# Two chunks of layer 1 used half a slab later in a DLRM tower kernel on one core

## The chip, the cores and the metric

The kernel runs on one core of one Trainium2 chip. The metric is the device time in microseconds (us) of one execution; lower is better. The core has a matrix engine (TensorE, PE in the profile; its weight loads are PEld), three engines for elementwise work (VectorE or DVE, ScalarE or ACT, GpSimd or POOL) and SyncE (SP), which here only starts transfers. Each engine runs its own instructions strictly in the order written and waits at semaphores.

## What is computed

39 embedding tables are looked up for a batch of 2048; each row has 16 numbers. Two layers of a compressed interaction network follow, then three dense layers:

```python
e = stack([tbl_f[ids[:, f]] for f in range(39)], axis=1)      # (2048, 39, 16)
x1 = relu(einsum('bhd,bmd,shm->bsd', e, e, W1) + b1)          # layer 1, s = 128
x2 = relu(einsum('bhd,bmd,shm->bsd', x1, e, W2) + b2)         # layer 2, s = 128
p1 = x1.sum(-1); p2 = x2.sum(-1)
h = relu(concat([p1, p2, dense_ctx]) @ W_top1 + b_top1)
h = relu(h @ W_top2 + b_top2)
y = h @ W_top3
```

All is in float32. For most products the kernel gets that precision from three matmuls on high and low parts: high by high, low by high, high by low.

## The kernel before

**Tiles, quarters, slabs, groups.** The batch is worked in 16 tiles of 128. A tile has four quarters q = 0 to 3, each of four of the 16 embedding dimensions; a quarter has four slabs d = 0 to 3, one dimension each, and a slab ten groups g = 0 to 9 of four fields (group 9 has three). Tile 0 and tile 15 are written out straight, tiles 1 to 14 are one hardware loop. The place of any work is a tuple (d, g) or (q, d, g): it is done right behind that group, on each engine's own list.

**Layer 2** fills the groups. For one group TensorE does three matmuls of 512 columns (L1210 to L1212) into one of five banks of PSUM (`parts`), so it can be five groups ahead of whoever empties the banks. Groups 0, 2, 4, 5, 7, 8 are emptied by ScalarE (L775), which scales each 128-column part by a field's value, the first three groups into `lanes`, the others into `scaled`. Groups 1, 3, 6, 9 are emptied by VectorE (L1059, L1065), which scales and adds, 15 instructions a slab. GpSimd starts, after each slab, a DMA that adds `scaled` to `lanes` (L597, the halves) and for the slab before one that adds a part of `lanes` to another (L604). Before group 5 ScalarE waits for the halves of two slabs before. Each quarter VectorE then folds the lanes in steps: steps 0 to 3 fold one slab each (L940; 1, 2, 3 in the next quarter), steps 4 to 7 add lanes of all four slabs (L945), step 8 applies relu into `relu_sum` (L950, L953). Every step waits for the one before (`fold_step`). Once per tile `relu_sum` is summed into p2 (L967, L970).

**Layer 1** of the coming quarter is strewn between those groups. Its products of field pairs are six chunks of 128 rows: VectorE multiplies two spread copies of the fields into `pairs` (L887). Chunks 2 to 5 are split into a high part by ScalarE (L671) and a low part by VectorE (L894), and TensorE uses them with three matmuls (L1169 to L1171). Chunks 0 and 1 are used whole (L1174). The pairs left over, `rest`, are made once per tile (L901), split (L680, L910) and copied by SyncE to where TensorE reads them (L504 to L506, used at L1157). All is summed in one bank, `x1_sum`, which ScalarE and VectorE take at (2, 7) and (2, 9) of the quarter (L688, L919, L924 or L929). A table entry `(d, g): (lead, c)` says that chunk c of the quarter `lead` ahead is worked there; two quarters ahead means the pair's other buffer. A chunk may only be made when TensorE has used the one before it in the same buffer.

**Fields of the next tile.** GpSimd gathers them row by row (L568). ScalarE copies them (L740, at `FIELDS_AT`), TensorE turns them (L1139, `TURN_AT`), ScalarE keeps the turned ones (L663, L664, `KEEP_AT`), and SyncE writes them to DRAM (L433 on), loads what rest needs (L373, L375) and spreads them for the chunks (L465, L468, L380, L386). In tile 0 all this stands one quarter later, as the gathers come later. SyncE's list within a tile is: spread for quarter 3, its rest copies, wait until all is read, write the next tile's fields, load rest, and then for quarters 0, 1, 2 of the next tile a spread and three rest copies. A spread waits until the pairs that use its buffer are made (L462), rest copies wait until the low part of rest is made (L500).

## Time and profile before

| | us |
|---|---|
| median of 3 runs | 2319.71 (2317.35 to 2329.16) |
| the profiled execution | 2319.44 |
| its span in the trace | 2317.4 |
| TensorE, weight loads, VectorE, ScalarE, GpSimd busy | 92%, 73%, 84%, 82%, 56% |

The span is what the trace covers; 2 us lie around it. The busy shares are of the span. TensorE's matmuls overlap, so its share is not that of its peak. The granted TensorE clock was full on average but for a few stretches.

### The profile page before, as it was taken

How to read it: one execution, taken by the hardware profiler on the slowest of the kernel's cores; microseconds unless marked ns; L12 is line 12 of the kernel's file. 1: busy time of each engine (PE TensorE's matmuls, PEld its weight loads, DVE VectorE, ACT ScalarE, POOL GpSimd, SP SyncE). 2: the span in 40 equal slices, each digit the busy share in tenths (PEclk: the TensorE clock that was granted, in tenths of full speed). 3: DMA queues.
4: the chain of work that ended last, by engine and by line, in shares of the span. 5: the costliest groups of instructions: out<-in, count | busy, mean ns of one | idle time of the engine just before them, and what ended most of it. 6: DMA issues, size and time to landing. Idle time of an engine off the chain costs nothing.

```text
span 2317.4 us, 45285 instructions
## 1 busy us (share of the span) xinstructions
PE 2135.4 (92%) x9089; PEld 1682.7 (73%) x9089; DVE 1954.6 (84%) x5325; ACT 1890.8 (82%) x6628; POOL 1287.1 (56%) x1198
## 2 busy tenths in 40 slices
PE   0788999999999999999999999999999999998998
PEld 0576777777777777777777777777777777776775
DVE  1678888889898888988898898889889888987983
ACT  1677888888898888888888888888888888887894
POOL 7567474656646464664646466464656646464220
PEclk9999999999999999999999999999999999999999
DMA  3778888988988898888889888988988898897680
GB/s 98 159 141 185 184 166 184 184 167 181 186 180 162 184 189 165 179 184 185 164 181 188 166 179 178 189 166 180 187 171 174 175 191 169 179 187 155 125 149 5
DMA packets 173740, 389.43 MB, mean 168 GB/s; under 512 B 32305, under 2 KB 57953, under 8 KB 173361
## 3 DMA queue, kind: packets, MB, share of 16 engines
q0 software_dynamic: 94944, 273.94, 65.4%
q1 hardware_dynamic: 78160, 112.92, 16.2%
q14 instruction: 187, 1.53, 0.2%
q10 hardware_dynamic: 434, 0.79, 0.1%
q8 instruction: 15, 0.25, 0.0%
HBM read 99.03 MB, written 7.35 MB: 46 GB/s over the span
## 4 chain that ended last, share of the span: by engine, by line
PE 74%; DVE 14%; issue 7%; POOL 2%; DMA 2%; DVEq 1%; ACT 1%; SPq 0%; POOLq 0%; ACTq 0%
PE parts L1210 20%; PE parts L1212 19%; PE parts L1211 19%; DVE lanes L1065 7%; PE x_sum L1174 5%; PE x_sum L1169 2%; PE x_sum L1170 2%; PE x_sum L1171 2%; DVE folded L945 2%; POOL rows L568 2%; DVE pairs L887 2%; DVE p_sum L924 1%; PE x_sum L1157 1%; DVEq L1064 1%; DMA lanes<-lanes 1%
## 5 line engine op out<-in xcount | busy, mean ns | idle before, releaser
L1065 DVE SCALAR_TENSOR_TENSOR lanes<-parts,act_fields,lanes 128x128 f32<-128x128 f32 x3328 | 951.5, 342 | 179.8 <-PE parts L1212 172.3
L1210 PE MATMUL parts<-w_high,x_high 128*128 128x512 f32 (+1 forms) x2560 | 1052.0, 411 | 44.2 <-DVE lanes L1065 30.2
L775 ACT ACTIVATE lanes<-parts,act_fields 128x128 f32<-128x128 f32 x3072 | 857.4, 411 | 226.3 <-PE parts L1212 222.4
L1212 PE MATMUL parts<-w_high,x_low 128*128 128x512 f32 (+1 forms) x2560 | 990.4, 387 | 2.7 <-issue 2.7
L1211 PE MATMUL parts<-w_low,x_high 128*128 128x512 f32 (+1 forms) x2560 | 987.3, 386 | 0.0
L775 ACT ACTIVATE scaled<-parts,act_fields 128x128 f32<-128x128 f32 x3072 | 871.8, 386 | 91.3 <-PE parts L1212 81.6
L568 POOL DMA_INDIRECT rows<-tbl,idx x663 | 803.0, 1211 | 202.5 <-issue 199.2
L597 POOL DMA_DIRECT2D lanes<-scaled x256 | 243.0, 949 | 697.2 <-ACT scaled L775 619.9
L1210 PEld LDWEIGHTS parts<-w_high,x_high 128*128 128x128 f32 x2560 | 482.1, 188 | 191.8 <-DVE lanes L1065 75.4
L1211 PEld LDWEIGHTS parts<-w_low,x_high 128*128 128x128 f32 x2560 | 482.4, 188 | 116.1 <-issue 30.5
L1212 PEld LDWEIGHTS parts<-w_high,x_low 128*128 128x128 f32 x2560 | 481.6, 188 | 101.6 <-issue 3.1
L604 POOL DMA_DIRECT2D lanes<-lanes x256 | 283.6, 1108 | 68.8 <-DMA lanes<-scaled 54.6
L887 DVE TENSOR_TENSOR pairs<-one,other 128x512 f32<-128x512 f32 x384 | 260.9, 680 | 7.4 <-DMA one<-spread_from 4.1
L940 DVE TENSOR_TENSOR folded<-lanes 128x640 f32<-128x640 f32 x256 | 209.4, 818 | 25.4 <-DVE relu_sum L953 9.2
L1174 PE MATMUL x_sum<-pairs,w 128*128 128x512 f32 x256 | 137.5, 619 | 62.2 <-DVE pairs L887 62.2
L945 DVE TENSOR_TENSOR folded<-folded 128x512 f32<-128x512 f32 x256 | 175.9, 687 | 4.5
L671 ACT ACTIVATE pairs_high<-pairs 128x512 fp32r<-128x512 f32 x256 | 166.6, 651 | 14.4 <-DVE pairs L887 14.1
L894 DVE TENSOR_TENSOR pairs_low<-pairs,pairs_high 128x512 fp32r<-128x512 f32 x256 | 174.2, 681 | 3.8 <-ACT pairs_high L671 3.7
L1065 DVE SCALAR_TENSOR_TENSOR lanes<-parts,act_fields,b_rows 128x128 f32<-128x128 f32 x256 | 88.1, 344 | 39.7 <-PE parts L1212 39.7
L1169 PE MATMUL x_sum<-pairs_high,w_high 128*128 128x512 f32 x256 | 101.2, 395 | 14.6 <-DVE pairs_low L894 14.6
L1174 PEld LDWEIGHTS x_sum<-pairs,w 128*128 128x128 f32 x256 | 43.6, 189 | 94.0 <-DVE pairs L887 82.0
L1170 PE MATMUL x_sum<-pairs_high,w_low 128*128 128x512 f32 x256 | 100.6, 393 | 0.0
(118 smaller groups left out, 893.4 us busy)
## 6 DMA issues: line engine op xcount, KB each, us to landing
lanes<-scaled POOLq DMA_DIRECT2D x256, 768.0 KB, 7.6
lanes<-lanes POOLq DMA_DIRECT2D x256, 256.0 KB, 7.6
other<-spread_from SPq DMA_DIRECT2D x189, 234.0 KB
one<-spread_from SPq DMA_DIRECT2D x128, 234.0 KB
rows<-tbl,idx POOLq DMA_INDIRECT x663, 2.3
rest<-rest_high SPq DMA_DIRECT2D x126, 64.0 KB
other<-spread_from SPq DMA_DIRECT2D x63, 66.0 KB
rest<-rest_low SPq DMA_DIRECT2D x63, 64.0 KB
```

The lines of the kernel that those rows point to most:

```text
L568: nc.gpsimd.indirect_dma_start(out=rows[:, f, :], out_offset=None, in_=tables[f], in_offset=bass.IndirectOffsetOnAxis(ap=rows_of[:, f:f + ...
L597: nc.gpsimd.dma_start(lanes[:, d, 0:HALF], scaled[:, d % 2, :], accum_op=ALU.add).then_inc(halves_added[d], 16)
L604: nc.gpsimd.dma_start(lanes[:, d, HALF - MORE:HALF], lanes[:, d, 0:MORE], accum_op=ALU.add).then_inc(more_added[d], 16)
L775: last_one = nc.scalar.activation(into, parts[:, g % BANKS, S2 * j:S2 * (j + 1)], ACT.Copy, scale=act_fields[:, m, i:i + 1])
L887: nc.vector.tensor_tensor(out=pairs[0:k, c, :], in0=one[0:k, q % 2, i, :], in1=other[0:k, q % 2, j, :], op=ALU.mult).then_inc(pairs_made, 1)
L940: nc.vector.tensor_tensor(out=folded[:, d, :], in0=lanes[:, d, MORE:MORE + FOLDED * S2], in1=lanes[:, d, MORE + FOLDED * S2:LANES * S2], o ...
L945: nc.vector.tensor_tensor(out=folded[:, :, S2 * into:S2 * (into + 1)], in0=folded[:, :, S2 * into:S2 * (into + 1)], in1=folded[:, :, S2 * ...
L1065: nc.vector.scalar_tensor_tensor(out=into, in0=part, scalar=scale, in1=into if made else b2_rows[:], op0=ALU.mult, op1=ALU.add).then_inc(t ...
L1174: nc.tensor.matmul(x1_sum[:], w1[0:k, c, :], pairs[0:k, c, :], start=begins, stop=False).then_inc(pairs_used, 1)
L1210: nc.tensor.matmul(into, high, w2_high[:, w], start=True, stop=False)
L1211: nc.tensor.matmul(into, high, w2_low[:, w], start=False, stop=False)
L1212: nc.tensor.matmul(into, low, w2_high[:, w], start=False, stop=True).then_inc(parts_made, 1)
```

## The change

It moves work between places in the lists; no instruction is added or taken away.

- TensorE uses chunk 0 after (0, 6) and not (0, 0), chunk 1 after (1, 1) and not (0, 4) (`USE_AT`). VectorE makes chunk 0 after (3, 9) and not (3, 6), two quarters ahead, and chunk 1 after (0, 1), one quarter ahead, and not (3, 9). Chunk 3 is made after (0, 6) now and not at (0, 3), chunk 2 after (0, 3) and not (0, 1). The high parts of chunks 2 and 3 go from (0, 4) and (0, 7) to (0, 7) and (1, 0), the low parts from (0, 6) and (0, 9) to (0, 9) and (1, 1).
- Fold steps 6 and 7, 8 and 0, which stood in two pairs after (3, 1) and (3, 3), stand one by one after (2, 9), (3, 1), (3, 3) and (3, 6).
- The sum of p2 goes from (0, 3, 9) to (1, 1, 9), the low part of rest from (1, 3, 9) to (2, 1, 9).
- In tile 0, the copy of the second tile's fields goes from (1, 2, 4) to (1, 3, 4), the turn from (1, 3, 2) to (2, 0, 2), the keeping from (1, 3, 4) to (2, 0, 4), and the work on rest from (2, 2, 1), (2, 2, 5), (2, 3, 1) to (2, 2, 6), (2, 3, 0), (2, 3, 3). In the other tiles these places stay.

```diff
-FIELDS_AT = (2, 4)
-TURN_AT = (3, 2)
-KEEP_AT = (3, 4)
+FIELDS_AT = (0, 2, 4)
+TURN_AT = (0, 3, 2)
+KEEP_AT = (0, 3, 4)
+FIRST_FIELDS_AT = (1, 3, 4)
+FIRST_TURN_AT = (2, 0, 2)
+FIRST_KEEP_AT = (2, 0, 4)
 LATER_AT = (1, 4)
 SOONER_AT = (1, 4)
 USE_ORDER = [0, 1, 2, 3, CHUNKS, 4, 5]
-PAIRS_AT = {(3, 6): (2, 0), (3, 9): (2, 1), (0, 1): (1, 2), (0, 3): (1, 3), (1, 1): (1, 4), (1, 3): (1, 5)}
-USE_AT = {(0, 0): (1, 0), (0, 4): (1, 1), (1, 4): (1, 2), (1, 6): (1, 3), (1, 8): (1, CHUNKS),
+PAIRS_AT = {(3, 9): (2, 0), (0, 1): (1, 1), (0, 3): (1, 2), (0, 6): (1, 3), (1, 1): (1, 4), (1, 3): (1, 5)}
+USE_AT = {(0, 6): (1, 0), (1, 1): (1, 1), (1, 4): (1, 2), (1, 6): (1, 3), (1, 8): (1, CHUNKS),
           (2, 2): (1, 4), (2, 5): (1, 5)}
-HIGH_AT = {(0, 4): (1, 2), (0, 7): (1, 3), (1, 5): (1, 4), (1, 7): (1, 5)}
-LOW_AT = {(0, 6): (1, 2), (0, 9): (1, 3), (1, 6): (1, 4), (1, 9): (1, 5)}
+HIGH_AT = {(0, 7): (1, 2), (1, 0): (1, 3), (1, 5): (1, 4), (1, 7): (1, 5)}
+LOW_AT = {(0, 9): (1, 2), (1, 1): (1, 3), (1, 6): (1, 4), (1, 9): (1, 5)}
 REST_AT = (1, 2, 1)
 REST_HIGH_AT = (1, 2, 5)
-REST_LOW_AT = (1, 3, 9)
-FIRST_REST_AT = (2, 2, 1)
-FIRST_REST_HIGH_AT = (2, 2, 5)
-FIRST_REST_LOW_AT = (2, 3, 1)
+REST_LOW_AT = (2, 1, 9)
+FIRST_REST_AT = (2, 2, 6)
+FIRST_REST_HIGH_AT = (2, 3, 0)
+FIRST_REST_LOW_AT = (2, 3, 3)
...
-FOLD_AT = {(0, 3): [1], (1, 3): [2], (2, 3): [3], (2, 6): [4, 5], (3, 1): [6, 7], (3, 3): [8, 0]}
+FOLD_AT = {(0, 3): [1], (1, 3): [2], (2, 3): [3], (2, 6): [4, 5], (2, 9): [6], (3, 1): [7],
+           (3, 3): [8], (3, 6): [0]}
 P1_AT = (0, 9)
-P2_AT = (3, 9)
+P2_AT = (1, 1, 9)
...
-                            if (d, g) == FIELDS_AT and q == (1 if first else 0) and not last:
+                            if (q, d, g) == (FIRST_FIELDS_AT if first else FIELDS_AT) and not last:
                                 copy_fields(t + 1)
...
-                            if (d, g) == P2_AT and q == 0 and not first:
+                            if (q, d, g) == P2_AT and not first:
                                 keep_p2(t - 1)
```

The conditions for the turn and the keeping are changed in the same way as that for the copy.

## Rows read from the trace of the kernel before

**Rows 1.** The page: the chain that ended last, by engine.

```profile
PE 74%; DVE 14%; issue 7%; POOL 2%; DMA 2%; DVEq 1%; ACT 1%; SPq 0%; POOLq 0%; ACTq 0%
```

**Rows 2.** Waits, whole run: who waited <- for whom: us in total, times, longest.

```profile
DVE lanes L1065 <- PE parts L1212: 212.0, 303, 3.6
...
PE x_sum L1174 <- DVE pairs L887: 62.2, 60, 1.9
...
PE parts L1210 <- DVE lanes L1065: 30.2, 49, 1.3
```

**Rows 3.** Timeline of TensorE: start, us, line, tiles, count, [idle before <- releaser].

```profile
1000.17 0.39 PE L1212 MATMUL parts<-w_high,x_low 128*128 128x512 f32 x1
1001.62 1.13 PE L1174 MATMUL x_sum<-pairs,w 128*128 128x512 f32 x2 [1.07 <-DVE pairs L887]
...
1032.11 0.50 PE L1210 MATMUL parts<-w_high,x_high 128*128 128x512 f32 x1 [0.60 <-DVE lanes L1065]
...
1033.45 0.39 PE L1210 MATMUL parts<-w_high,x_high 128*128 128x512 f32 x1
1033.68 0.40 PE L1211 MATMUL parts<-w_low,x_high 128*128 128x512 f32 x1
...
1035.37 1.12 PE L1174 MATMUL x_sum<-pairs,w 128*128 128x512 f32 x2 [1.06 <-DVE pairs L887]
```

**Rows 4.** Timeline of VectorE, the same quarter, slab 3.

```profile
1028.57 0.34 DVE L1065 SCALAR_TENSOR_TENSOR lanes<-parts,act_fields,b_rows 128x128 f32<-128x128 f32 x1
...
1029.61 1.41 DVE L945 TENSOR_TENSOR folded<-folded 128x512 f32<-128x512 f32 x2
1030.94 1.11 DVE L1065 SCALAR_TENSOR_TENSOR lanes<-parts,act_fields,lanes 128x128 f32<-128x128 f32 x4
1031.97 0.68 DVE L953 SCALAR_TENSOR_TENSOR relu_sum<-folded,relu_sum 128x512 f32<-128x512 f32 x1
1032.86 0.83 DVE L940 TENSOR_TENSOR folded<-lanes 128x640 f32<-128x640 f32 x1 [0.21 <-DVE relu_sum L953]
...
1034.64 0.68 DVE L887 TENSOR_TENSOR pairs<-one,other 128x512 f32<-128x512 f32 x1
```

**Rows 5.** Waits of SyncE's DMA queue, whole run.

```profile
SPq L500 <- DVE rest_low L910: 191.3, 15, 13.9
```

**Rows 6.** Timelines, tiles 0 and 1; last a window's busy times, clock and DMA.

```profile
111.33 1.02 PE L1174 MATMUL x_sum<-pairs,w 128*128 128x512 f32 x2
...
140.15 0.72 ACT L740 ACTIVATE fields<-rows 128x624 f32<-128x624 f32 x1 [7.31 <-DMA rows<-tbl,idx]
...
150.74 0.40 SPq L433 DMA_DIRECT2D spread_from<-fields_t  x1
...
152.66 1.02 PE L1174 MATMUL x_sum<-pairs,w 128*128 128x512 f32 x2
...
173.35 0.69 DVE L901 TENSOR_TENSOR rest_pairs<-rest_pairs,rest_other 128x512 f32<-128x512 f32 x1 [1.91 <-DMA rest_other<-spread_from]
...
187.37 1.10 PE L1174 MATMUL x_sum<-pairs,w 128*128 128x512 f32 x2 [1.00 <-DVE pairs L887]
...
224.33 2.08 PE L1174 MATMUL x_sum<-pairs,w 128*128 128x512 f32 x2 [1.88 <-DVE pairs L887]
...
260.64 1.13 PE L1174 MATMUL x_sum<-pairs,w 128*128 128x512 f32 x2 [1.09 <-DVE pairs L887]
...
130.00:145.00 15.00, 8.62 (x33) 6.86 (x32) 6.51 (x18) 6.88 (x26) 7.33 (x8) 0.86 0.42 77
```

**Rows 7.** Timelines of ScalarE and GpSimd: the accumulating DMAs and who needs them.

```profile
220.29 3.20 ACT L775 ACTIVATE scaled<-parts,act_fields 128x128 f32<-128x128 f32 x12 [3.99 <-DMA lanes<-scaled]
...
1028.08 0.97 POOL L597 DMA_DIRECT2D lanes<-scaled  x1 [2.44 <-ACT scaled L775]
...
1036.37 0.87 POOL L604 DMA_DIRECT2D lanes<-lanes  x1 [0.53 <-DMA lanes<-scaled]
...
1040.86 1.14 ACT L775 ACTIVATE scaled<-parts,act_fields 128x128 f32<-128x128 f32 x4
```

More of the change, by code:

```diff
@@ L801, in tile @@
                                 copy_act_fields(0)
-                            if (d, g) == KEEP_AT and q == (1 if first else 0) and not last:
+                            if (q, d, g) == (FIRST_KEEP_AT if first else KEEP_AT) and not last:
                                 keep_fields_t(t + 1, second=first)
@@ L1219, in tile @@
                                               nth=1 if first and q + lead == 1 else None)
-                            if (d, g) == TURN_AT and q == (1 if first else 0) and not last:
+                            if (q, d, g) == (FIRST_TURN_AT if first else TURN_AT) and not last:
                                 turn_fields(t + 1)
```

## The prediction

> **What bounds the kernel now.** I read the chain of work that ended last first, then the waits of the whole run, then the timeline of one ordinary quarter on each engine. A place is written (d, g): slab d of a quarter and group g in it; a quarter in front where it matters. The chain is 74% TensorE, with 14% VectorE in between [rows 1], so TensorE's idle time is what can be won. It has two repeating stalls and some single ones. The waits name the first: TensorE waited 60 times, 62.2 us in all, for a product of chunk pairs made by VectorE (L1174 <- L887); the second is the wait for VectorE's terms, 30.2 us [rows 2].
>
> In the timeline they are easy to see. Matmuls of 512 columns follow each other every 0.23 us (1033.45 and 1033.68 [rows 3]). The last matmul of group (0, 0) begins at 1000.17, the next one, chunk 0, only at 1001.62: 1.45 instead of 0.23, so **1.22 us lost** [rows 3]. Chunk 0 of the following quarter comes at 1035.37, so a quarter takes 33.75 us [rows 3]. The other stall stands before (3, 8): matmul at 1032.11 after 0.60 idle [rows 3], released by the terms of (3, 3), which VectorE began at 1030.94 and which last 1.11 [rows 4].
>
> Why chunk 0 is late is seen on VectorE in the same quarter. After (3, 1), begun 1028.57, come folds 6 and 7 (1.41), then (3, 3) at 1030.94, then the relu fold (0.68) and, after 0.21 of waiting for it, fold 0 (0.83), then (3, 6), and only at 1034.64 the product of chunk 0 [rows 4]. TensorE, which may be five groups ahead, wants it at 1034.15, 0.70 after the slab's start at 1033.45 [rows 3].
>
> **Part 1: chunks 0 and 1 half a slab later.** TensorE now uses chunk 0 after (0, 6) and chunk 1 after (1, 1); VectorE makes them after (3, 9) and after (0, 1) of the next quarter. Replay the same quarter with the durations of the rows. VectorE after the split of x1 is at 1028.57. Fold 6 now comes first: a step of a pair that takes 1.33 from start to start (1029.61 to 1030.94), 0.67 each. So fold 6 until 1029.24, (3, 1) with 1.04 until 1030.28, fold 7 until 1030.95, (3, 3) until 1031.98: the same instant as before (1031.97), so TensorE's (3, 8) still begins at about 1032.1 and **the second stall stays as it is**. What is new is that (3, 1) ends 0.67 later, at 1030.28 and not 1029.61. TensorE wants its bank for (3, 6) at about 1029.95 (three groups of 0.70 before the break at 1032.11 less its idle): it waits some 0.4 there and, as (3, 8) is fixed by (3, 3), that much less at (3, 8). Splitting one stall in two costs a restart; between 0 and 0.1 us a quarter, I take 0.05.
>
> Next, the relu fold until 1032.58, (3, 6) (no wait for the relu fold now, since a group of terms lies between the dependent steps, which hides the 0.21) until 1033.62, fold 0 (0.74) until 1034.36, (3, 9) (0.78) until 1035.14, chunk 0 until 1035.74. TensorE without the stall reaches its new place after (0, 6) at 1033.45 + 7 x 0.69 = 1038.3. So chunk 0 is ready 2.5 us ahead. Chunk 1 is ready after (0, 1), about 1037.4, and used 4 us later still. The wait goes wholly, and nothing of the kind takes its place: chunks 2 and 3 are made at the places of (0, 3) and (0, 6), used after (1, 4) and (1, 6), over 4 us later. The copies of high parts that ScalarE makes for them go from (0, 4), (0, 7) to (0, 7), (1, 0), one group before the low parts; this is the tightest new pair, 0.4 us of slack by the same replay, and VectorE there has spare time before slab 2, so I cost it at nothing, 0.3 us a quarter if it is gone.
>
> The bound below: 60 x 1.22 = **73 us**; minus 60 x 0.05 = 3 for the split stall: **70 us**. Could it be more? TensorE also pays up to 0.1 us of slower restart around each break, so up to 79.
>
> **Part 2: the sum of p2 and rest_low.** The sum of p2 (two short VectorE instructions) goes from (0, 3, 9) to (1, 1, 9), rest_low from (1, 3, 9) to (2, 1, 9), once per tile each. They leave slab 3, where VectorE is behind, for slab 1. VectorE as a whole still has 212.0 us of waiting for TensorE's terms, 3.3 a quarter [rows 2], and the replay puts it behind slab 1 and in slab 2. So nothing on the path either way, gain 0 to 0.7 a tile, I take 0. But rest_low holds up SyncE's queue: the copies of rest for the next tile's quarter 0 wait for it, 191.3 us in 15 waits already now [rows 5], and behind them stand the spread for quarter 1, its copies, and the spread for quarter 2. They now start some two slabs (16 us) later, and the spread for quarter 1 about 4 to 5 us later than its other wait would let it. Its first reader is chunk 0 of quarter 1 at (3, 3, 9), over a quarter and a half away; the copies' reader, (3, 1, 8), a quarter away. Hidden.
>
> **Part 3: the first tile.** ScalarE comes to the copy of the second tile's fields after (1, 2, 4) and waits 7.3 us for the last gathered row, until 140.15 [rows 6]. GpSimd's gathers set that instant, and they are not moved. The copy is now one slab later. ScalarE stood at 132.84, a slab takes about 8 us, so it arrives at about 140.5: the wait goes. Quarter 1 took 111.33 to 152.66 = 41.33 us [rows 6]; it has no chunk 0 wait, so without the fields' wait it should take an ordinary quarter less its 1.22, 32.5. The 8.8 us are more than the wait of 7.3, as the granted clock fell after the break: 0.86 of full speed on average in 130 to 145 us [rows 6], which with the two levels of 2.4 and 1.2 GHz is some 4 us at the lower. The turn (five transposes, 0.7) only changes its quarter. What is late next is the chain behind the turn: fields written at 150.74, the rest loads, VectorE's product of rest at 173.35 after a DMA wait of 1.91 [rows 6]. By the replay TensorE turns at about 145.5 and the write starts near 148.5, so the data land near 171, while VectorE comes to its new place (2, 2, 6) at about 168: a wait of 0 to 4 us instead of 1.9. I take 1 us more. Net **-8**, bounds -4 and -10.
>
> **The sum.** 2319.44 for the profiled execution (the median of three is 2319.71, so no correction): 2319.4 - 70 - 8 = 2241; with a fraction of the restart cost back, **2240**.
>
> **What is shortened: the slack of the accumulating DMAs.** ScalarE, before its scaled group (d, 5), waits until the halves of two slabs before have landed. For slab 2's halves the distance shrinks: GpSimd issued them at 1028.08, they had landed by 1036.37, ScalarE wanted them at 1040.86: 4.5 us spare [rows 7]. In the new order the stall of 1.2, the chunk before that group (0.86, now behind it) and a high copy (0.5) go out of that distance: about 1.9 us spare. The landing will be no sooner, since the same bytes move in 0.965 of the time.
>
> Here the Trainium skill speaks against the change. DMA: Bandwidth & Descriptors, section SWDGE vs HWDGE vs iDMA, says that transfers issued by software on GpSimd and those of SyncE's queue use the same DMA engines, which take turns between the queues. By that rule SyncE's rest copies and spread, which now meet slab 2's halves in quarter 2, would lengthen just the landing whose slack shrinks. The trace agrees with the mechanism in the tile's edge at 220 us, where ScalarE waited 3.99 us for halves [rows 7]; whether it bites in ordinary tiles no row of before can show, and it is the second and third rival.
>
> **Rivals.** (1) VectorE's backlog: fold 6 ahead of (3, 1) is paid in full, 0.67 x 62 quarters = 41: 2281. For it: (3, 1) becomes late. Against: the replay has (3, 3) at the same time. (2) Halves land late mildly: 0.5 us a quarter, 62 x 0.5 = 31: 2271. (3) **Slower**: halves miss ScalarE's group (0, 5) and (3, 5) of quarter 3 to 0 in each tile by 4 us as at 220 us, and TensorE's clock falls. The price is in the quarters around that event: 187.37 to 224.33 and on to 260.64 [rows 6] are 36.96 + 36.31 against 2 x 33.75, so 5.8 us. Twice in each of 14 tiles: +162, giving 2402. It decides once halves need over about 12 us from issue where 8.3 were seen [rows 7]. Once per tile would be +81 and no change. (4) The change does not do what it says: another chunk, or a high part, is awaited in place of chunk 0 by the same 1.2 us. Only the first tile is won: 2311.
>
> **Numbers.** Forecast 0.64; rival 1 0.14; rival 2 0.10; rival 3 0.06 slower; rival 4 and the once-per-tile form of 3 together 0.06, no change. The forecast's own bounds, from 79 + 10 saved to 64 + 4, are 2230 to 2252. The range reaches to rivals 1 and 2: 2228 to 2284. Under 0.5% (11.6 us) a measurement of this kernel cannot tell a change from none; faster by more 0.88, within 0.06, slower 0.06.
>
> **What would show it.** Right: no wait of L1174 for L887 in ordinary quarters; quarters of 32.5 us; a tile of 130 and not 134.7; TensorE's waits for VectorE's terms at (3, 6) and (3, 8) that add up to what (3, 8) alone had; no 7.3 us wait of the fields' copy. Wrong: waits of ScalarE's scaled groups on landed halves in ordinary tiles (rivals 2, 3), granted clock under 1.00 there, or over 1.3 us of idle before L1210 per quarter (rival 1).

## The result, and the profile after

The changed kernel takes 2289.95 us (median of 4, 2287.91 to 2296.62); the kernel before, on the same chip, 2319.07. The ratio is 0.987 (0.984 to 0.991): faster by 29 us, where 79 were forecast, and outside the range of 2228 to 2284. The profiled execution took 2288.72, its span is 2286.7 where it was 2317.4.

First the engines' busy times and the chain that ended last, from the page of the kernel after (busy us, share of the span, instructions; then shares of the chain by engine and line):

```profile
PE 2143.4 (94%) x9089; PEld 1681.7 (74%) x9089; DVE 1933.3 (85%) x5325; ACT 1903.9 (83%) x6628; POOL 1275.8 (56%) x1198
...
PE 56%; DMA 17%; DVE 9%; issue 6%; SPq 6%; ACT 3%; POOL 2%; DVEq 1%; ACTq 0%; POOLq 0%
PE parts L1214 16%; PE parts L1216 14%; PE parts L1215 14%; DMA rest_other<-spread_from 6%; DMA lanes<-lanes 5%; DVE lanes L1069 5%; PE x_sum L1178 3%; DMA other<-spread_from 2%; PE x_sum L1173 2%; PE x_sum L1175 2%; PE x_sum L1174 2%; SPq L377 2%; DMA spread_from<-fields_t 2%; POOL rows L572 2%; DVE folded L949 2%
```

(All lines of the code are four further down than before: L1210 is L1214, L901 is L905.) In the chain of before, VectorE had 14% and transfers 2% [rows 1]; now it is 9% and **17% transfers**, with the loads of rest and the adding of lanes by name. So something that was hidden is on the path. The waits of the whole run say where (columns as in [rows 2]):

```profile
DVE lanes L1069 <- PE parts L1216: 170.3, 205, 2.4
...
POOL lanes L608 <- DMA lanes<-scaled: 84.1, 57, 6.9
PE parts L1214 <- DVE lanes L1069: 60.8, 85, 3.4
...
DVE folded L944 <- DMA lanes<-lanes: 36.4, 18, 6.5
DVE rest_pairs L905 <- DMA rest_other<-spread_from: 34.5, 16, 4.0
```

The 62.2 us that TensorE waited for pairs [rows 2] are gone, with no row in their place. But its wait for VectorE's terms has doubled, from 30.2 to 60.8, and VectorE itself waits in 18 folds and in all 16 products of rest for transfers. In before those folds waited 7.0 us, 4 times.

What is the loss per place? I measured each quarter from the last matmul of chunk 2, behind (1, 4), to the same in the next quarter, which stands at the same place in both kernels. Means over tiles 2 to 14, in us:

| stretch | before | after | what lies in it |
|---|---|---|---|
| quarter 3 to 0 | 33.78 | 33.79 | the tile's edge |
| 0 to 1 | 33.76 | **32.26** | the turn of the next fields; before, also the sum of p2 |
| 1 to 2 | 33.47 | 33.77 | product of rest; before, also its low part; after, the sum of p2 |
| 2 to 3 | 33.74 | 33.31 | fold 1 of quarter 3; after, also the low part of rest |
| tile | 134.75 | 133.14 | |

The stretch 0 to 1 has neither a loop edge nor an awaited transfer in it; I call it clean. It is 1.50 us shorter than before, more than the 1.22 forecast. Only one quarter in four is clean. The others give back 1.53, 1.51 and 1.05, together **4.1 of the 5.7 us** that four clean quarters would win in a tile. What is left is 1.6 a tile, 20.9 us in these 13 tiles; the eight stretches before them bring 5.9 and the last three 3.6. That is 30.4 of the 30.7 us between the spans.

**Give-back one: the tile's edge.** VectorE after, around the start of a tile (start, us, line, tiles, count, [idle before]):

```profile
1020.38 0.69 DVE L891 TENSOR_TENSOR pairs<-one,other 128x512 f32<-128x512 f32 x1
1023.43 0.35 DVE L1069 SCALAR_TENSOR_TENSOR lanes<-parts,act_fields,b_rows 128x128 f32<-128x128 f32 x1 [2.36 <-PE parts L1216]
```

and TensorE in the same stretch:

```profile
1020.58 0.39 PE L1216 MATMUL parts<-w_high,x_low 128*128 128x512 f32 x1
...
1022.62 0.39 PE L1216 MATMUL parts<-w_high,x_low 128*128 128x512 f32 x1
1024.62 0.50 PE L1214 MATMUL parts<-w_high,x_high 128*128 128x512 f32 x1 [1.61 <-DVE lanes L1069]
```

The profile names TensorE as the releaser of VectorE's 2.36 us, but the group in question, (0, 1), was done at 1020.58 + 0.39 = 1020.97, when VectorE was still in its product. So the last 2.4 us are VectorE's own: here it turns in its hardware loop. Five groups on, TensorE waits 1.61 for the bank. Such pauses, 1.7 to 2.4 us, stand at all 13 edges between two turns of the loop. They were there before too; TensorE and VectorE of before at one of them:

```profile
1036.80 0.40 PE L1212 MATMUL parts<-w_high,x_low 128*128 128x512 f32 x1
```

```profile
1038.24 0.35 DVE L1065 SCALAR_TENSOR_TENSOR lanes<-parts,act_fields,b_rows 128x128 f32<-128x128 f32 x1 [1.54 <-PE parts L1212]
```

Group (0, 1) was done at 1037.20, VectorE came at 1038.24. There TensorE had itself lost 1.06 to chunk 0 [rows 3] just before, so it came to the bank later and the pause cost nothing.

**Give-back two: the loads of rest.** SyncE after, the first and the last of the eight loads and the spread that follows; then GpSimd's next halves, VectorE, whose product reads the loads, and TensorE:

```profile
1058.18 0.72 SPq L377 DMA_DIRECT2D rest_pairs<-spread_from  x1
...
1063.87 0.59 SPq L379 DMA_DIRECT2D rest_other<-spread_from  x1
1066.23 0.86 SPq L469 DMA_DIRECT2D one<-spread_from  x1
```

```profile
1062.76 0.97 POOL L601 DMA_DIRECT2D lanes<-scaled  x1 [1.05 <-ACT scaled L779]
```

```profile
1075.30 0.69 DVE L905 TENSOR_TENSOR rest_pairs<-rest_pairs,rest_other 128x512 f32<-128x512 f32 x1 [2.11 <-DMA rest_other<-spread_from]
```

```profile
1083.79 0.50 PE L1214 MATMUL parts<-w_high,x_high 128*128 128x512 f32 x1 [1.08 <-DVE lanes L1069]
```

The last load lands 11.4 us after it is started, and VectorE at (1, 2, 1) is there first, by 1.4 to 2.8 us in every tile of the loop. The same places before, the last load, the next halves and the product:

```profile
1077.78 0.59 SPq L375 DMA_DIRECT2D rest_other<-spread_from  x1
```

```profile
1079.28 0.97 POOL L597 DMA_DIRECT2D lanes<-scaled  x1 [3.21 <-ACT scaled L775]
```

```profile
1087.97 0.68 DVE L901 TENSOR_TENSOR rest_pairs<-rest_pairs,rest_other 128x512 f32<-128x512 f32 x1
```

There the product waits for nothing. How early the loads were is not in the waits, but it is in the trace, which records each instant at which the loads' semaphore rises; wherever a product waits in after, it starts 0.02 us behind the last of these events, so that event is the landing. In tiles 1 to 14 of before, the last one comes 4.3 to 5.7 us after the last load's start and 3.8 to 5.1 us ahead of the product; after, it comes 10.8 to 12.1 us after the last start and is what the product waits for. So VectorE did not come much sooner: **the same eight loads land some 6 us later**. What else changed beside them is where the next halves stand: before, GpSimd starts them 0.4 to 1.7 us behind the last load, after, 0.5 to 1.2 us ahead of it.

**Give-back three: fold 1 of quarter 3.** GpSimd starts the adding DMA, SyncE at the same time the late copies and the spread, and VectorE waits:

```profile
1114.38 1.28 POOL L608 DMA_DIRECT2D lanes<-lanes  x1
...
1124.01 0.87 POOL L608 DMA_DIRECT2D lanes<-lanes  x1 [2.20 <-DMA lanes<-scaled]
```

```profile
1107.62 1.55 SPq L469 DMA_DIRECT2D one<-spread_from  x1
...
1120.29 1.22 SPq L510 DMA_DIRECT2D rest<-rest_low  x1
```

```profile
1125.68 0.83 DVE L944 TENSOR_TENSOR folded<-lanes 128x640 f32<-128x640 f32 x1 [1.03 <-DMA lanes<-lanes]
```

The DMA of 1114.38 needs 11.3 us from its start to the fold, where 7.0 is the median of its kind.

### The profile page after: what moved, and what is told of

Read it like the earlier page. It is cut to its first block, busy times and chain, and to the rows that moved or that the text cites. A ratio compares the mean times of both kernels' runs of the same rounds, so it can differ in the third digit from the quotient of the medians.

```text
span 2286.7 us, 45285 instructions
## 1 busy us (share of the span) xinstructions
PE 2143.4 (94%) x9089; PEld 1681.7 (74%) x9089; DVE 1933.3 (85%) x5325; ACT 1903.9 (83%) x6628; POOL 1275.8 (56%) x1198
## 3 DMA queue, kind: packets, MB, share of 16 engines
q14 instruction: 187, 1.53, 0.2%
## 4 chain that ended last, share of the span: by engine, by line
PE 56%; DMA 17%; DVE 9%; issue 6%; SPq 6%; ACT 3%; POOL 2%; DVEq 1%; ACTq 0%; POOLq 0%
PE parts L1214 16%; PE parts L1216 14%; PE parts L1215 14%; DMA rest_other<-spread_from 6%; DMA lanes<-lanes 5%; DVE lanes L1069 5%; PE x_sum L1178 3%; DMA other<-spread_from 2%; PE x_sum L1173 2%; PE x_sum L1175 2%; PE x_sum L1174 2%; SPq L377 2%; DMA spread_from<-fields_t 2%; POOL rows L572 2%; DVE folded L949 2%
## 5 line engine op out<-in xcount | busy, mean ns | idle before, releaser
L1214 PE MATMUL parts<-w_high,x_high 128*128 128x512 f32 (+1 forms) x2560 | 1060.0, 414 | 67.7 <-DVE lanes L1069 60.8
L779 ACT ACTIVATE lanes<-parts,act_fields 128x128 f32<-128x128 f32 x3072 | 872.1, 406 | 122.2 <-PE parts L1216 114.9
L572 POOL DMA_INDIRECT rows<-tbl,idx x663 | 791.5, 1194 | 203.1 <-issue 199.5
L1214 PEld LDWEIGHTS parts<-w_high,x_high 128*128 128x128 f32 x2560 | 482.1, 188 | 249.2 <-DVE lanes L1069 125.7
L944 DVE TENSOR_TENSOR folded<-lanes 128x640 f32<-128x640 f32 x256 | 210.1, 821 | 38.2 <-DMA lanes<-lanes 36.4
L1178 PE MATMUL x_sum<-pairs,w 128*128 128x512 f32 x256 | 130.7, 592 | 0.0
L1175 PE MATMUL x_sum<-pairs_low,w_high 128*128 128x512 f32 x256 | 100.8, 394 | 0.0
```

The lines of the kernel that those rows point to most:

```text
L572: nc.gpsimd.indirect_dma_start(out=rows[:, f, :], out_offset=None, in_=tables[f], in_offset=bass.IndirectOffsetOnAxis(ap=rows_of[:, f:f + ...
L779: last_one = nc.scalar.activation(into, parts[:, g % BANKS, S2 * j:S2 * (j + 1)], ACT.Copy, scale=act_fields[:, m, i:i + 1])
L944: nc.vector.tensor_tensor(out=folded[:, d, :], in0=lanes[:, d, MORE:MORE + FOLDED * S2], in1=lanes[:, d, MORE + FOLDED * S2:LANES * S2], o ...
L1178: nc.tensor.matmul(x1_sum[:], w1[0:k, c, :], pairs[0:k, c, :], start=begins, stop=False).then_inc(pairs_used, 1)
L1214: nc.tensor.matmul(into, high, w2_high[:, w], start=True, stop=False)
```

## The experiments

All ratios are to the kernel before on the same chip, with the 95% interval; times in us are medians, each on the chip of its run.

**rest_low back, rest later, and both.** Two kernels undo or move one suspected cause each, from the kernel after; the third does both.

```diff
# low_back
-REST_LOW_AT = (2, 1, 9)
+REST_LOW_AT = (1, 3, 9)
# rest_later
-REST_AT = (1, 2, 1)
-REST_HIGH_AT = (1, 2, 5)
+REST_AT = (1, 2, 6)
+REST_HIGH_AT = (1, 3, 0)
```

> The changed kernel with one place put back: the low part of rest again at (1, 3, 9) and not (2, 1, 9). Theory (rest_low late makes SyncE send rest copies, a spread and more copies in one string while the halves of quarter 2 are moving, and fold 1 of quarter 3 waits 1.3 to 2.3 us for its DMA): that wait goes, the stretches between chunk 2 of quarters 2 and 3 fall from 33.1 to 33.9 us to about 32.5, and some 0.5 us come off the next; 14 tiles by 1 to 1.5 us make 14 to 20 us less, about 2270. Rival (VectorE's backlog in slab 3 is what costs, and rest_low there adds its 0.6 us): the stretch from quarter 1 to 2 grows by 0.6 and the whole is no faster than the changed kernel, 2290 to 2298.

> The changed kernel with the product of rest for the next tile at (1, 2, 6) and not (1, 2, 1), its high part at (1, 3, 0) and not (1, 2, 5), as in the first tile. Theory (VectorE waits 1.4 to 2.8 us at (1, 2, 1) for the rest loads, and TensorE then waits for VectorE): the loads land before the new place, 3.4 us later, the wait is gone, the stretch from quarter 1 to 2 falls from 33.2 to 34.5 us to about 32.4; 14 by 1.3 make 18 us less, about 2272. Rival (the 0.6 us of rest beside folds 4 and 5 add to VectorE's backlog ahead of slab 3): the wait goes but the stretch stays above 33.0 and less than 8 us are won.

> The changed kernel with both moves: the low part of rest at (1, 3, 9), the product of rest at (1, 2, 6) with its high part at (1, 3, 0). Theory (two separate costs of DMA timing): the gains add, 2290 less 14 to 20 less 18, about 2254, with only the stretch across the tile's edge still near 33.7. Rival (one cost only moves into the other, or VectorE's backlog takes it): less than 1.3 times the larger of the two single gains.

Measured: low_back 0.980 (0.977 to 0.983), 2272.1 us; rest_later 0.981 (0.978 to 0.984), 2273.4; both_moved 0.974 (0.971 to 0.977), 2258.8. Each takes away its own wait and leaves the other. Waits of low_back, then of rest_later:

```profile
DVE rest_pairs L905 <- DMA rest_other<-spread_from: 32.9, 16, 4.4
...
DVE folded L944 <- DMA lanes<-lanes: 12.5, 4, 5.1
```

```profile
DVE folded L944 <- DMA lanes<-lanes: 37.0, 24, 4.4
...
DVE rest_pairs L905 <- DMA rest_other<-spread_from: 6.2, 2, 4.2
```

The stretch 2 to 3 falls from 33.31 to 32.26 with the one, 1 to 2 from 33.77 to 32.86 with the other. In low_back the edge's stretch grows from 33.79 to 34.10. Both costs are shown, and they add: by the spans of the traces 14.6 and 14.8 us alone, 29.2 together; by the ratios 17, 15 and 30, each of these give or take some 10. In rest_later and both_moved 0.6 us is left in the stretch 1 to 2, with hardly a transfer waited for. In both_moved TensorE waits 0.84 us there for VectorE's terms in slab 3 of quarter 1, where all_three, below, has 0.24. That is the rival recorded for rest_later, in a mild form: at (1, 2, 6) the product of rest stands beside folds 4 and 5, and VectorE comes late to slab 3.

**rest_low late, from the kernel before.** Only `REST_LOW_AT = (2, 1, 9)`.

> The kernel before with the low part of rest alone moved from (1, 3, 9) to (2, 1, 9). Theory (the string of SyncE's DMAs that it makes costs only where the distance between halves and their readers is short, and here the wait for chunk 0 still pads every quarter): stretches stay at 33.75, 33.5, 33.75, ratio 0.999 to 1.001. Rival (the string costs by itself): fold 1 of quarter 3 waits for its DMA here too, the stretch from quarter 2 to 3 is 1 us longer, 14 us more, ratio 1.006.

Measured: 1.000 (0.998 to 1.002), tiles of 134.78. The same move that costs some 15 us in the changed kernel costs nothing in the kernel before. So a price of zero was right for the kernel in whose profile I read it. That the stall at chunk 0 is what gave the transfers their time is the likely reason; the run shows only that the cost needs the chunks' and folds' change beside it.

**The chunks alone, and with the folds,** from the kernel before: only `PAIRS_AT`, `USE_AT`, `HIGH_AT` and `LOW_AT`; then `FOLD_AT` as well.

> The kernel before with the chunks' places alone changed (products, uses, high and low parts of chunks 0 to 3); folds, sum of p2, low part of rest and the first tile stay. Theory (the wait for chunk 0 is worth about 1.45 us a quarter, the tile's edge gives back 1.5 a tile and the wait for the rest loads 1.3 a tile, the other edits win nothing): 60 by 1.45 less 14 by 2.8 is 48 us less than before, ratio 0.979. Rival (the new fold order is what lets VectorE keep up, so without it the second stall grows): less than 30 us, ratio above 0.987, and TensorE's idle before group (3, 8) over 1.0 us in all quarters.

> The kernel before with the chunks' places and the fold order changed. Theory (the stall of slab 3 is fixed by the terms of (3, 3) in either order): within 3 us of the chunks alone. Rival of the prediction (fold 6 ahead of group (3, 1) is paid in full, 0.67 us a quarter): 41 us slower than the chunks alone. Rival on the other side (spread folds are what wins): over 10 us faster than the chunks alone.

Measured: 0.991 (0.989 to 0.994), 2298.0 us, and 0.980 (0.977 to 0.982), 2271.8. **With the folds apart the kernel is 26 us faster**; I had given that nothing. In the traces 16 of these are in the tiles 2 to 14 (133.19 to 131.94 a tile), and those are the folds'. Some 7 more lie in the stretches before, where chunks_alone has one of 41.4 us with a late write of fields (below); that the folds have to do with it is not shown. The chunks and the folds are also 18 us faster than the whole change (2290), and no slower than low_back (0.980), which is the whole change with rest_low put back. So beyond chunks and folds the change wins nothing that shows: rest_low late loses, and the sum of p2 with the first tile's places is even. Why the folds matter is seen on VectorE in slab 3 of the chunks alone, and on TensorE beside it:

```profile
1024.42 0.68 DVE L953 SCALAR_TENSOR_TENSOR relu_sum<-folded,relu_sum 128x512 f32<-128x512 f32 x1
1025.31 0.83 DVE L940 TENSOR_TENSOR folded<-lanes 128x640 f32<-128x640 f32 x1 [0.21 <-DVE relu_sum L953]
1026.05 1.90 DVE L1065 SCALAR_TENSOR_TENSOR lanes<-parts,act_fields,lanes 128x128 f32<-128x128 f32 x7
```

```profile
1024.56 0.50 PE L1210 MATMUL parts<-w_high,x_high 128*128 128x512 f32 x1 [0.60 <-DVE lanes L1065]
...
1027.22 0.49 PE L1210 MATMUL parts<-w_high,x_high 128*128 128x512 f32 x1 [0.48 <-DVE lanes L1065]
...
1031.22 0.50 PE L1210 MATMUL parts<-w_high,x_high 128*128 128x512 f32 x1 [0.28 <-DVE lanes L1065]
```

The pair of steps 8 and 0 stands ahead of the terms of (3, 6) for 1.63 us (1024.42 to 1026.05). While TensorE waited for chunk 0 anyway, no one saw it. Without that wait, the terms of (3, 6) are the next thing TensorE is short of: 0.48 and 0.28 of new idle behind the old 0.60. The stretches 0 to 1 and 2 to 3 are 33.16 and 33.17 with the chunks alone, and 32.48 and 32.26 with the folds apart; the other two, with the edge and rest in them, are no shorter (34.06 and 33.14, where they were 33.93 and 32.93).

**VectorE's loop.** The second suspect at the edge: is the pause the loop's turn, or a late transfer? Two tiles a turn in the kernel after; the same in both_moved; then seven a turn in both_moved:

```diff
-            with nc.Fori(1, TILES - 1, engines=[dve.engine], hint_back_edge=True) as t:
+            with nc.Fori(1, TILES - 1, 2, engines=[dve.engine], hint_back_edge=True) as t:
                 tile(t)
+                tile(t + 1)
```

> The changed kernel with VectorE's hardware loop alone holding two tiles per turn, 7 turns and not 14; nothing else differs. Theory (at the loop's edge VectorE stands still 1.7 to 2.4 us before group (0, 1), which was beside TensorE's wait for chunk 0 before and is now TensorE's wait of up to 1.6 us): in every second tile VectorE's pause and TensorE's wait at (0, 6) vanish, the stretch from quarter 3 to 0 falls there from 33.8 to about 32.5, 7 by 1.3 make 9 us less, about 2281. Rival (the pause comes from what VectorE waits for there, the copied fields or TensorE's own loop edge): it stays in all tiles and the time stays within 2 us of 2290.

> The changed kernel with the low part of rest at (1, 3, 9), the product of rest at (1, 2, 6), its high part at (1, 3, 0), and VectorE's loop holding two tiles per turn. Theory (three separate costs): the kernel with both moves less 7 by 1.3, ratio to before 0.970, near 2247, stretches of 32.25, 32.25, 32.86, 32.26 us in every second tile. Rival (the second copy of the loop's body costs instruction fetches elsewhere): no faster than both moves, ratio 0.974 or more.

> The changed kernel with the low part of rest at (1, 3, 9), the product of rest at (1, 2, 6), its high part at (1, 3, 0), and VectorE's loop holding seven tiles per turn (two turns). Theory (each turn of VectorE's loop costs TensorE 1.3 us or more): six of the seven edges left with two tiles per turn go, 6 by 1.5 make 9 us less than that version, ratio 0.968; one long stretch across a tile's edge stays. Rival (VectorE runs through seven tiles of code and has to fetch it): no gain over two tiles per turn, ratio 0.972 or more.

Measured: 0.985 (0.982 to 0.989) where the kernel after had 0.987 (0.984 to 0.991), so the ratio alone does not tell; both_and_pairs 0.972 (0.969 to 0.975); both_sevens 0.967 (0.965 to 0.970), 2243.2 us. The trace does tell. VectorE of dve_loop_pairs at an edge inside a turn, then TensorE after an edge at which the loop turns:

```profile
613.91 0.68 DVE L891 TENSOR_TENSOR pairs<-one,other 128x512 f32<-128x512 f32 x1
614.51 0.34 DVE L1069 SCALAR_TENSOR_TENSOR lanes<-parts,act_fields,b_rows 128x128 f32<-128x128 f32 x1
```

```profile
748.70 0.50 PE L1215 MATMUL parts<-w_high,x_high 128*128 128x512 f32 x1 [1.39 <-DVE lanes L1069]
```

Inside a turn the pause is gone, at a turn it stands: the pause is the loop's. The edge stretches alternate between 32.25 and 33.7 to 34.4 us. The pauses over 1.2 us at (0, 1) of the loop are 13 in the kernel after, 6 with two tiles a turn (7 turns, 6 edges between them), none with seven, where one was left to expect. The edge stretches average 32.26 there. With two tiles a turn a part is lost again in the last tile, whose stretch 0 to 1 takes 41.2 and 41.1 us, where it takes 37.9 after and 36.4 in both_moved; with seven it takes 37.7. Why was not followed.

**Why are the loads late: their company or their shape?** One theory was that they share the DMA engines with the spread that SyncE starts 2.4 us behind them. Here SyncE holds that spread back until rest has landed. The other theory was their shape: each of the eight loads takes 2 x 9 rows. Here they are sixteen of 9 rows each, with the same bytes.

```diff
# spread_held
+                    sp.wait_ge(rest_spread, t * REST_LOADS + 2 * REST_LOADS)
+                    sp.sem_inc(spread_begun)
# loads_split
-                eng.dma_start(rest_other[rows_of, :],
-                              from_dram(q, REST_PARTNER, [0, 2], [2 * row, REST_HALF])).then_inc(rest_spread, 16)
+                for i in range(2):
...
+                    eng.dma_start(rest_other[half_rows, :],
+                                  from_dram(q, REST_PARTNER, [2 * row, REST_HALF])).then_inc(rest_spread, 16)
```

> The changed kernel in which SyncE, after starting the rest loads of the next tile in the loop, waits until they have landed before it starts the spread for quarter 0. Theory (that spread, begun 1.8 us behind the last rest load where 3.7 lay between before, stretches the landing of the loads): VectorE's wait at (1, 2, 1) falls from 1.4 to 2.8 us to below 1, the stretch from quarter 1 to 2 from about 33.6 to 33.0 or less, 8 us or more won in all. Rival (the landing is set by the loads themselves and by the halves of GpSimd; what changed is that VectorE comes sooner): the wait and the stretches stay within 0.3 us.

> The changed kernel with each of the eight rest loads of 18 rows (2 by 9) split into two of 9 rows; the same bytes, sixteen DMAs. In the changed kernel the rest product starts 11.4 us after SyncE starts the last load (1063.87 to 1075.30), and 11.9 us with the spread held back. Theory A (the two-by-nine shape makes a load slow): from the start of the last load to the product falls under 8 us. Theory B (the loads queue behind GpSimd's halves, issued while they are started): it stays at 9 us or more, and as the last start comes some 5 us later, VectorE's wait at (1, 2, 1) grows to 4 us or more and the kernel is 20 us or more slower.

Measured: spread_held 0.987 (0.984 to 0.989), as without it. SyncE's last load and the spread in that kernel, then VectorE:

```profile
1056.69 0.59 SPq L379 DMA_DIRECT2D rest_other<-spread_from  x1
1068.97 0.86 SPq L469 DMA_DIRECT2D one<-spread_from  x1
```

```profile
1068.67 0.69 DVE L907 TENSOR_TENSOR rest_pairs<-rest_pairs,rest_other 128x512 f32<-128x512 f32 x1 [2.65 <-DMA rest_other<-spread_from]
```

With nothing behind them in SyncE's queue the loads still land 12.0 us after the last start. The theory of the spread falls. GpSimd's halves, the other company, were not held. loads_split: 0.977 (0.975 to 0.980), 2263.2 us:

```profile
1048.63 0.52 SPq L381 DMA_DIRECT2D rest_other<-spread_from  x1
```

```profile
1053.02 0.68 DVE L907 TENSOR_TENSOR rest_pairs<-rest_pairs,rest_other 128x512 f32<-128x512 f32 x1
```

The loads have landed under 4.4 us from the last start, with the spread right behind them, and nothing waits. Put beside each other (ranges over tiles 1 to 14, from the semaphore events; us from the last load's start):

| kernel | next halves start | loads have landed | product of rest |
|---|---|---|---|
| before | 0.4 to 1.7 behind | 4.3 to 5.7 | 3.8 to 5.1 after the landing |
| after | 0.5 to 1.2 ahead | 10.8 to 12.1 | waits |
| spread_held | 0.4 to 1.5 ahead | 10.0 to 12.0 | waits, but in one tile |
| loads_split | 4.7 to 6.5 ahead | 2.6 to 4.0 | 0.9 to 1.6 after the landing |

So it is not the shape alone: the 2 x 9 loads were in before too, and landed early there. It is the shape in the company that the change gave it. In the 14 traces with the eight loads, 196 strings in all, a string has landed within 6.0 us where the next halves start 0.42 us or more behind its last load, with one exception of 11.1; where they start sooner, it takes 9.0 to 12.9. In low_late_alone the one tile with the halves at 0.06 took 9.0, the other thirteen 5.1 to 5.5. With nine rows a load the halves are in the midst of the string and do no such harm; they themselves then land in 6.0 to 6.4 us, where they take 9.3 to 10.2 after. That the halves are the cause is the likely reading; no run moves them alone.

The stretch 1 to 2 is 32.25 here, with the product at (1, 2, 1). That says nothing on the 0.6 of rest_later, where the product stands elsewhere.

The Trainium skill has a rule for this in DMA: Bandwidth & Descriptors, section Why a DMA increments its semaphore by 16 and not by 1: the number of DMA engines on which such a transfer runs is the largest up to 16 that divides the outermost sizes of source and destination. By it the 2 x 9 form would run on 2 and the form of 9 rows on 9. The two landings after agree in direction. The trace's semaphore events agree too: three for each of the old loads (24 a string) and ten for each of the new (160), one more than 2 and 9. Which engines they were, no view shows.

**The first tile's places,** alone from the kernel before, and taken out of both_and_pairs:

```diff
# first_tile_alone, from before (the other way round in pairs_old_first)
+FIRST_FIELDS_AT = (1, 3, 4)
+FIRST_TURN_AT = (2, 0, 2)
+FIRST_KEEP_AT = (2, 0, 4)
-FIRST_REST_AT = (2, 2, 1)
+FIRST_REST_AT = (2, 2, 6)
```

> The kernel before with the places of the first tile alone changed (copy, turn and keeping of the second tile's fields, work on rest). Theory: the first long stretch between chunk 2 of quarters falls from 41.3 to about 33 us, as ScalarE's 7.3 us wait goes, and the next ones give back 3 to 5 us through a longer wait for the rest loads; net 3 to 6 us less, 2313. Rival (all of the 8.6 us stay): 2308 to 2310. Rival (all is given back): no change within 1 us.

> The version with both moves and two tiles per turn, with the places of the first tile put back to those of the kernel before. Theory (the first tile's part wins 8.6 us in its quarter 1 and gives a part back in the quarters behind it): 3 to 8 us slower than with the new places, ratio 0.974. Rival (all is given back through the later rest loads of the second tile): equal within 1.5 us.

Measured: 0.999 (0.997 to 1.001), which tells nothing of 8 us or less by itself; and 0.975 (0.973 to 0.977) for the old places where both_and_pairs had 0.972 (0.969 to 0.975). The traces tell more. In first_tile_alone the stretch of quarter 1 falls from 41.3 to 33.9, and the next rises from 34.8 to 41.3, with VectorE waiting for rest:

```profile
176.97 0.69 DVE L904 TENSOR_TENSOR rest_pairs<-rest_pairs,rest_other 128x512 f32<-128x512 f32 x1 [6.48 <-DMA rest_other<-spread_from]
```

Its profiled execution, the slowest of its ten, has also a stretch of 43.9 us in the next tile. There the last write of the fields took 10.2 us to land, where 3.4 is the median, and SyncE started the loads 10.3 us behind it. chunks_alone has the like of it once (9.2 us, stretch 41.4); in the others it is 5.9 us at most. Its cause is open. A third pair bears on these places: chunks_and_folds and low_back, 0.980 both, differ in them and in the sum of p2 alone.

**All three causes taken away:** loads split (with rest at its place), rest_low at (1, 3, 9), seven tiles a turn.

> The changed kernel with its three costs removed at their causes: rest loads split into nine rows each (the product of rest stays at (1, 2, 1)), the low part of rest at (1, 3, 9), VectorE's loop with seven tiles per turn. Theory (these three and the undisturbed quarter of 32.26 us account for the loop): all four stretches of a tile at 32.25 to 32.30, a tile 129.05, 14 by 0.6 less than the version with both moves and sevens, near 2235, ratio 0.964. Rival (the rest product at (1, 2, 1) and rest_low at (1, 3, 9) together overload VectorE in quarter 1): the stretch from quarter 1 to 2 stays at 32.8 or more and the time at 2243.

Measured: **0.963 (0.961 to 0.965), 2229.0 us**. It beats both kernels, the changed one by 61 us in the medians and 56 by the ratios. All four kinds of stretch are 32.25 to 32.31 on average. Its waits:

```profile
DVE lanes L1071 <- PE parts L1219: 177.5, 218, 4.5
...
PE parts L1217 <- DVE lanes L1071: 15.5, 47, 1.4
```

TensorE's wait for terms, 60.8 after, is 15.5; no product of rest waits in the loop. The sum closes within 4 us: 14 tiles of 4.1 us given back are 57, and 2290 - 57 = 2233. How much each of the three alone would win in this company was not run.

## Why the prediction was wrong

**Right: what bounds the kernel, and the first stall.** No matmul of chunk 0 waits in an ordinary quarter, and halves did not miss ScalarE there: its wait for them is 8.4 us in 9 times, so rivals 2 and 3 as put did not come. Rival 1, a fold paid in full every quarter, would have made the clean quarter longer than 32.5, and it is 32.26.

**Part 1, the terms.** The wait of 1.22 went, and a quarter without a give-back won 1.50. In three quarters of four the old stall before (3, 8), priced as unchanged, shrank as well: from 0.60 to 0.24 in an ordinary quarter of all_three (in all, 15.5 us in 47 waits for terms, where [rows 2] have 30.2 in 49). The clean quarter 0 to 1 has no such stall in either kernel, as the turn's transposes stand there; what its other 0.3 are was not followed. That was a small miss to the good side. The larger one is attribution. The replay treated the fold order as neutral, but chunks alone win 0.6 us in a clean quarter and not 1.2; the folds bring the other 0.7 to 0.9. I looked only at step 6 ahead of (3, 1). The pair 8 and 0 ahead of (3, 6) was in the same replay, where I counted only the 0.21 that parting them saves. What I left out is to replay the new chunks with the *old* fold order: that would have shown what the folds' move is for.

**"60 x 1.22": the step that failed.** The sum took each removed stall at full price in every quarter. A stall on TensorE is time in which all others catch up; its price is paid out only where nothing else comes to be late once it is gone. "Nothing of the kind takes its place" and "Hidden" were the words for that, and three things did take its place, once per tile each, 4.1 us together:

- The edge. The quarter that I replayed is the one before an edge, and the replay ran straight across it ("chunk 1 is ready after (0, 1), about 1037.4"), although VectorE stands still from 1036.70 to 1038.24 in that very place of before. 1.5 us a tile, 14 tiles: 21 us.
- The loads of rest at (1, 2, 1). In before VectorE took them without a wait, so no wait row named them, and I checked only the first tile's. They were not near to late: they landed 4.6 us ahead of their reader in most tiles, more than the stall that went. Nor did the reader come much sooner: from the write of the fields to the product of rest it was 22.4 us in before (1065.61 to 1087.97), and after VectorE is there 21.8 us behind the write (1051.44 to 1073.2). What moved is the landing, from 17.7 to 23.8 us behind the write, while the next halves came from behind the last load to ahead of it. The sum took every landing in the loop as it stood. 1.5 a tile: 21 us. It was inconsistent too: for the first tile I allowed a wait of up to 4 us on just this transfer, and none in 14 others.
- rest_low. **"Hidden" was wrong.** I followed who reads the copies and the spread, over a quarter away, and that was right; none of those was late. What they cost is what they do to another queue's transfer on the same DMA engines: they now fall together with the adding DMAs before fold 1 of quarter 3, and there was not the slack in the changed kernel that low_late_alone shows in the old one. 1.05 a tile is 15 us; low_back measured 14.6 by the spans and 17 by the ratios. The Trainium skill's rule that I had cited against the change (DMA: Bandwidth & Descriptors, SWDGE vs HWDGE vs iDMA: the engines take turns between queues) fits that; the trace agrees, 11.3 us against a median of 7.0. I attached it to the wrong reader, ScalarE's halves with 1.9 us spare. The reader without spare was VectorE's fold, behind the second of the two DMAs.

**Part 3, -8, bounds -4 to -10.** ScalarE's wait went, as forecast; in quarter 1 the stretch fell from 41.3 to 32.8. But what was late next was mis-sized: VectorE waited 4.0 us for rest, the end of my range of 0 to 4, not 2.9, and TensorE 3.4 of it:

```profile
171.82 0.69 DVE L905 TENSOR_TENSOR rest_pairs<-rest_pairs,rest_other 128x512 f32<-128x512 f32 x1 [4.02 <-DMA rest_other<-spread_from]
```

```profile
174.68 0.50 PE L1214 MATMUL parts<-w_high,x_high 128*128 128x512 f32 x1 [3.40 <-DVE lanes L1069]
```

That stretch rose from 34.8 to 38.9, and another in tile 1 is 39.4, with a fold that waits 6.54 for an adding DMA (before had 39.5 one quarter earlier). So the first eight stretches win only 5.9 us, the chunks' share of them included. By the pair of kernels with and without these places they win 1.4 us in the first eight stretches of the traces, lose 0.8 in the whole spans, and win 3.5 in the medians and 8 by the ratios, whose intervals overlap; first_tile_alone and the pair chunks_and_folds and low_back show none. The gain of 8 is not shown, and whether there is any is open.

**The test I had named** would have pointed there at once: "quarters of 32.5 us; a tile of 130" came out as 32.26 and 133.1. A right quarter and a wrong tile mean that the loss comes once per tile, at places. Give-backs that come once per tile stood in the list only as a form of rival 3, with a chance for the no-change case and none for the middle. The range ended at 2284 because the least gain considered, short of no change, was rival 1's at 2281, by another cause. (The 64 in the forecast's own lower bound is worked out nowhere; 73 less 60 x 0.1 is 67.)

**Left open.** What VectorE waits for in the loop's turn, and why the one turn that seven tiles leave shows no pause; the single slow write of fields; the long stretches in the first and the last tiles (up to 37.7 us even in all_three); whether it is the halves that make the 2 x 9 loads late, and whether in the loads the number of DMA engines or another property of the shape decides.

## What to carry to other kernels

When a stall of the busiest engine is taken away in every repetition, look at each place that comes once per outer turn (loop edge, loads, copies) and ask what it will meet then. A wait of zero in the old trace does not say how early a transfer was; its last semaphore event and its reader do. Even 4.6 us of slack did not save the loads here, as a landing time is no constant: removing the stall also moved another queue's transfers against them. When a transfer is moved, or when others move against it, ask not only who reads it but which other queue's transfer it will now meet, and who waits for that. After the change compare stretch by stretch before looking at single waits: a clean stretch shows the true size of the gain, and the others name the places that give it back.

## What was not expected of the hardware

- VectorE pauses 1.7 to 2.4 us at each turn of its hardware loop, although the loop is written with a hint for its back edge; with seven tiles a turn no pause over 1.2 us is left, not even at the one edge that the loop still turns at.
- A string of eight loads of 18 rows, each written as 2 x 9, 36 KB, lands 4.3 to 5.7 us after its last start where GpSimd's next halves start 0.4 us or more behind it, and 10.8 to 12.1 us where they start ahead of it. The same bytes as sixteen 9-row loads land in 2.6 to 4.0, with the halves in their midst.
- An adding DMA of 256 KB with a median of 7.0 us took 11.3 from its start to its reader when SyncE's copies and spread ran beside it.
